# A state-space layer and a mixture of experts on one core: the normalised rows change from channel-major to token-column-major

### Which function is being tuned?

```
# x: (8, 1024, 256); A, C: 256 channels x 32 complex modes
xh = layernorm(x)
K[d, l] = 2 * Re(sum_n C[d, n] * exp(dtA[d, n] * l))        # one long filter for each channel
y = causal_convolution(xh, K)                                # over l, per channel and batch
x = x + layernorm(gelu(y) @ W.T + b)
h = gelu_tanh(layernorm(x) @ w1[e] + b1[e])                  # 1024 tokens for each of 8 experts
x = x + layernorm(h @ w2[e] + b2[e])
```

### Which lines change?

`xn` becomes `[p, half, column, 128 channels]`: the 128 channels of a half lie next to each other, the 64 columns of a channel 128 elements apart. All that writes and reads `xn` follows. The carried states `z` go from `(chunk, q, k, batch)` to `(q, k, chunk, batch)`, and the two adds that form them become one. The Toeplitz matrices of a group are loaded in two halves, the upper first, and `within` takes the upper half of the channels first. In the feed-forward the second tile's residual and statistics go in two pairs; some matmuls whose result is not used, which keep the clock, are added or moved.

```diff
-        z = big[:, 0:(C - 1) * D].rearrange("p (s c q k b) -> p s c q k b", s=2, c=C - 1, q=GQ, k=2)
+        z = big[:, 0:(C - 1) * D].rearrange("p (s q k c b) -> p s q k c b", s=2, c=C - 1, q=GQ, k=2)
...
-              "xn": ctx.enter_context(nc.sbuf_tensor("xn", [P, D, CB], F32)),
+              "xn": ctx.enter_context(nc.sbuf_tensor("xn", [P, KD, CB, P], F32)),
...
+        PER = P // GC
+
+        def channels(g):
+            return xn[:, g // PER, :, g % PER * GC:g % PER * GC + GC]
...
-                src = bass.AP(io["kpad"].tensor, g * (GC * 2 * P), [[1, P], [2 * P, GC], [1, P]])
-                sp.dma_start(toeps_full[g % 2], src).then_inc(toep_in[g % 2], 16)
+                for h in (1, 0):
+                    src = bass.AP(io["kpad"].tensor, (g * GC + h * HC) * 2 * P, [[1, P], [2 * P, HC], [1, P]])
+                    sp.dma_start(toeps_full[g % 2][:, h * HC:h * HC + HC], src).then_inc(toep_in[g % 2][h], 16)
...
-                    last = act.activation(xn[:, :, c * B + b], xraw[:, b, c], ACT.Identity,
+                    last = act.activation(xn[:, :, c * B + b], xraw[:, b, c].rearrange("p (h d) -> p h d", h=KD), ACT.Identity,
                                           scale=rstd[:, b, c:c + 1], bias=nmr[:, b, c:c + 1])
...
-                act.activation(xn[:, g * GC + j:(g + 1) * GC:J], psY[:, j], ACT.Gelu,
+                act.activation(channels(g)[:, :, j:GC:J], psY[:, j].rearrange("p q c -> p c q"), ACT.Gelu,
                                scale=1.0 / K_SCALE).then_inc(gelu_done, 1)
...
-                act.activation(xg[:, g % 2, 0], xn[:, g * GC:g * GC + HC], ACT.Copy).then_inc(x_hi, 1)
+                act.activation(xg[:, g % 2, 0], channels(g)[:, :, 0:HC].rearrange("p c d -> p d c"), ACT.Copy).then_inc(x_hi, 1)
...
                             last = pe.matmul(psZ[N * j:N * j + N, q // HQ, at:at + SB],
                                              tin[:, i % 2, q % 2, k, N * j:N * j + N],
-                                             xn[:, g * GC + J * q + j, 0:SB],
+                                             channels(g)[:, 0:SB, J * q + j],
                                              start=True, stop=True, skip_group_check=True)
...
-                pe.wait_ge(toep_in[g % 2], 16 * (g // 2) + 16)
-                pe.wait_ge(x_lo, g + 1)
+                pe.wait_ge(toep_in[g % 2][1], 16 * (g // 2) + 16)
                 for j in range(J):
                     if g >= 1:
                         pe.wait_ge(gelu_done, J * g - J + j + 1)
+                    for q in range(HQ, GQ):
+                        pe.matmul(psY[:, j, q], toeps_full[g % 2][:, J * q + j], channels(g)[:, :, J * q + j],
+                                  start=(q == HQ), stop=False, skip_group_check=True)
+                pe.wait_ge(toep_in[g % 2][0], 16 * (g // 2) + 16)
+                pe.wait_ge(x_lo, g + 1)
+                for j in range(J):
                     for q in range(HQ):
-                        for n, (tk, xk) in enumerate(TERMS):
+                        for tk, xk in TERMS:
                             last = pe.matmul(psY[:, j, q], toeps[g % 2][:, J * q + j, :, tk], xg[:, g % 2, xk, J * q + j],
-                                             start=(q == 0 and n == 0), stop=False, skip_group_check=True)
-                    for q in range(HQ, GQ):
-                        last = pe.matmul(psY[:, j, q], toeps_full[g % 2][:, J * q + j], xn[:, g * GC + J * q + j],
-                                         start=False, stop=False, skip_group_check=True)
+                                             start=False, stop=False, skip_group_check=True)
...
+            def keep_clock_of_k(g, n):
+
+                pe.wait_ge(k_lo, g)
+                for _ in range(n):
+                    pe.matmul(psK[:, P:512], sh["wp"][:, 0, 0, 0:P], sh["wp"][:, 0].rearrange("p k d -> p (k d)")[:, 0:512 - P],
                               start=True, stop=True, skip_group_check=True)
...
             def turned_states(g):
+                if g == G - 1:
+                    keep_clock_of_k(g, 5)
                 turn(g, 0)
                 for i in range(ROUNDS):
-                    if i == 0 and 1 <= g < G - 1:
+                    if i == 0 and g >= 1:
                         kernel_values(g)
...
-                    for k in range(2):
-                        parts = sprod[:, h, k].rearrange("p (q e) (c b) -> p q e c b", e=2, b=B)
-                        to = z[:, g % 2, :, h * HQ:h * HQ + HQ, k].rearrange("p c q b -> p q c b")
-                        tt(to, parts[:, :, 0], parts[:, :, 1], ALU.add).then_inc(scale_step, 1)
+                    parts = sprod[:, h].rearrange("p k q c -> p k (q c)").rearrange("p k (q e c) -> p k q e c", e=2, c=SB)
+                    to = z[:, g % 2, h * HQ:h * HQ + HQ].rearrange("p q k c b -> p k q (c b)")
+                    tt(to, parts[:, :, :, 0], parts[:, :, :, 1], ALU.add).then_inc(scale_step, 1)
...
-                tt(xg[:, g % 2, 1], xn[:, g * GC:g * GC + HC], xg[:, g % 2, 0], ALU.subtract).then_inc(x_lo, 1)
+                tt(xg[:, g % 2, 1], channels(g)[:, :, 0:HC].rearrange("p c d -> p d c"), xg[:, g % 2, 0], ALU.subtract).then_inc(x_lo, 1)
...
-                        tile = sh["xn"][:, h * P:(h + 1) * P, bass.ds(c * B + e, 1)].rearrange("p d o -> p (d o)")
+                        tile = sh["xn"][:, h, bass.ds(c * B + e, 1)].rearrange("p o d -> p (o d)")
                         last = pe.transpose(ps_yT[:, r, h, t], tile, ident)
...
-            keep_clock(20)
+            keep_clock(25)
...
-                add_z(1, 1)
+                residual(1, 1, 0)
                 lower(0, 0, 1)
-                x1_stats(1, 1)
+                residual(1, 1, 1)
```

More of the change, by code:

```diff
@@ L156, in mixer @@
         k_done, k_hi, k_lo, k_stored, toep_in, toep_used = (
-            sem("k_done"), sem("k_hi"), sem("k_lo"), sem("k_stored"), [sem("toep_in0"), sem("toep_in1")], sem("toep_used"))
+            sem("k_done"), sem("k_hi"), sem("k_lo"), sem("k_stored"), [[sem(f"toep_in{k}{h}") for h in range(2)] for k in range(2)], sem("toep_used"))
         turned, tin_ready, z_ready, scale_step, rec_step, y_ready, gelu_done = (
@@ L160, in mixer @@
             sem("gelu_done"))
-        SCALE_STEPS, REC_STEPS, TRIG_STEPS, MAG_STEPS = 6, 3 * (C - 2), 5, 7
+        SCALE_STEPS, REC_STEPS, TRIG_STEPS, MAG_STEPS = 4, 3 * (C - 2), 5, 7
         EARLY, LATE, WEIGHTS_AT, SCALING_AT, CARRIES_AT = 28, 17, 14, 24, 34
         xn = sh["xn"]
+        PER = P // GC
+        def channels(g):
+            return xn[:, g // PER, :, g % PER * GC:g % PER * GC + GC]
         ident = sh["const"][:, C_ID:C_ID + P]
@@ L256, in normalise @@
                     pool.wait_ge(nmr_ready, SEGMENT_OF[b] + 1)
-                    last = ts(xn[:, :, c * B + b], xraw[:, b, c], rstd[:, b, c:c + 1], nmr[:, b, c:c + 1],
+                    last = ts(xn[:, :, c * B + b], xraw[:, b, c].rearrange("p (h d) -> p h d", h=KD), rstd[:, b, c:c + 1], nmr[:, b, c:c + 1],
                               ALU.mult, ALU.add)
@@ L269, in magnitudes @@
                     if k == 6 and g >= 4:
-                        pool.wait_ge(scale_step, SCALE_STEPS * (g - 3) + 3)
+                        pool.wait_ge(scale_step, SCALE_STEPS * (g - 3) + 2)
                     tt(mag[:, g % 2, :, P - 2 * n:P - n], mag[:, g % 2, :, P - n:P],
@@ L469, in states @@
                 if i % 2 == 0 and g >= 1:
-                    pe.wait_ge(scale_step, SCALE_STEPS * (g - 1) + 3 * (i // 2) + 1)
+                    pe.wait_ge(scale_step, SCALE_STEPS * (g - 1) + 2 * (i // 2) + 1)
                 for q in range(2 * i, 2 * i + 2):
@@ L505, in keep_clock @@
                     pe.matmul(psZ[:, 0], sh["wp"][:, 0, 0, 0:P], sh["wp"][:, 0].rearrange("p k d -> p (k d)"),
+                              start=True, stop=True, skip_group_check=True)
+            def keep_clock_of_k(g, n):
+                pe.wait_ge(k_lo, g)
+                for _ in range(n):
+                    pe.matmul(psK[:, P:512], sh["wp"][:, 0, 0, 0:P], sh["wp"][:, 0].rearrange("p k d -> p (k d)")[:, 0:512 - P],
                               start=True, stop=True, skip_group_check=True)
@@ L515, in between @@
                             last = pe.matmul(psY[:, j, q, B:CB], tabs[g % 3][rows, k, q],
-                                             z[rows, g % 2, :, q, k, :], start=False,
+                                             z[rows, g % 2, q, k].rearrange("p c b -> p (c b)"), start=False,
                                              stop=(q == GQ - 1 and k == 1), skip_group_check=True)
@@ L550, in _ @@
                 if there(g + 1):
-                    if g + 1 == G - 1:
-                        kernel_values(g + 1)
                     turned_states(g + 1)
@@ L624, in scaled @@
                     if g >= 1:
-                        dve.wait_ge(scale_step, n - SCALE_STEPS + 3 * h + 3)
+                        dve.wait_ge(scale_step, n - SCALE_STEPS + 2 * h + 2)
```

(32 more changed lines are left out.)

### What does the profiler show before the change?

The page is one execution under the profiler, slowest core; times in us unless marked ns, Lnnn a source line. Parts: engine busy times, 40 slices in busy tenths (PEclk is TensorE's granted clock), DMA queues, the critical chain, the costliest instruction groups (busy, mean ns, idle before and its releaser), DMA issues.

```text
span 628.2 us, 15190 instructions
## 1 busy us (share of the span) xinstructions
PE 545.4 (87%) x6067; PEld 413.3 (66%) x6067; DVE 513.0 (82%) x1245; ACT 402.7 (64%) x676; POOL 150.7 (24%) x205
## 2 busy tenths in 40 slices
PE   2105199999999879999999999999999999999995
PEld 1004188888887546777777777777777777776674
DVE  4998999999984878778878878888888888888455
ACT  2779457777335376766767676676676766767652
POOL 1798422220000212222022121130212212212101
PEclk9655689999999999999999999999999999999998
DMA  6900425545595411122232223204313323100112
GB/s 219 349 27 1 112 68 135 138 133 142 140 258 192 170 34 52 50 102 75 103 101 68 77 87 116 76 33 135 110 34 101 90 87 103 43 9 26 34 35 68
DMA packets 71938, 61.76 MB, mean 98 GB/s; under 512 B 1920, under 2 KB 69696, under 8 KB 71872
## 3 DMA queue, kind: packets, MB, share of 16 engines
q1 hardware_dynamic: 71872, 60.83, 31.4%
HBM read 52.17 MB, written 8.65 MB: 97 GB/s over the span
## 4 chain that ended last, share of the span: by engine, by line
PE 61%; DVE 4%; ACT 1%; POOL 1%; issue 0%; DVEq 0%; POOLq 0%
PE ps_f L1186 25%; PE ps_a L1169 25%; PE ps_z L1148 6%; PE ps_yT L1137 2%; PE ps_hT L1158 2%; POOL rstd_c L963 1%; DVE xres L1309 1%; DVE stats_c L1315 1%; ACT big L1005 1%; DVE hT L1345 0%; DVE stats_c L1275 0%; DVE zproj L1269 0%; DVE big L1288 0%; ACT a L1022 0%; DVE big L1341 0%
## 5 line engine op out<-in xcount | busy, mean ns | idle before, releaser
L1186 PE MATMUL ps_f<-big,a 128*128 128x256 f16 x1536 | 187.3, 273 | 0.0
L1169 PE MATMUL ps_a<-hT,big 128*128 128x512 f16 x768 | 186.2, 379 | 0.1
L1186 PEld LDWEIGHTS ps_f<-big,a 128*128 128x128 f16 x1536 | 150.9, 98 | 28.3
L1022 ACT ACTIVATE a<-ps_a,b_now 128x512 f16<-128x512 f32 x128 | 88.0, 687 | 121.1 <-PE ps_a L1169 120.6
L1350 DVE TENSOR_TENSOR a<-big,a 128x512 f16<-128x512 f32 x128 | 87.1, 689 | 72.2 <-ACT big L1025 71.8
L963 POOL TENSOR_TENSOR rstd_c<-var,minus_half_c 128x4 f32<-128x4 f32 (+1 forms) x51 | 61.8, 1211 | 336.3 <-DVE var L1257 336.3
L1169 PEld LDWEIGHTS ps_a<-hT,big 128*128 128x128 f16 x768 | 75.0, 98 | 64.5 <-DVE hT L1345 0.4
L1025 ACT ACTIVATE big<-ps_a,b_now 128x512 f32<-128x512 f32 x128 | 87.2, 681 | 0.0
L442 PE MATMUL psT<-constants,tab 128*128 128x128 f32 x96 | 19.0, 330 | 52.7 <-DVE tab L613 43.2
L442 PEld LDWEIGHTS psT<-constants,tab 128*128 128x128 f32 x96 | 12.1, 163 | 57.3 <-DVE tab L613 43.9
L1148 PE MATMUL ps_z<-wp,yT 128*128 128x256 f16 x384 | 47.2, 273 | 1.1 <-DVE zproj L1269 0.6
(11 more groups left out here) (194 smaller groups left out, 866.3 us busy)
## 6 DMA issues: line engine op xcount, KB each, us to landing
big<-in_L_ffn_w_dram SPq DMA_DIRECT2D x16, 1024.0 KB, 5.2
big<-in_L_attn_x_dram SPq DMA_DIRECT2D x8, 1024.0 KB, 12.1
big<-kpad SPq DMA_DIRECT2D x4, 2048.0 KB, 10.2
temps<-kpad SPq DMA_DIRECT2D x4, 2048.0 KB, 10.2
trig<-in_L_attn_x_dram SPq DMA_DIRECT2D x16, 512.0 KB, 5.4
out_dram<-big SPq DMA_DIRECT2D x15, 512.0 KB, 2.9
b<-in_L_ffn_b_dram SPq DMA_DIRECT2D x8, 128.0 KB, 4.6
kpad<-big SPq DMA_DIRECT2D x32, 4.0 KB
```

The costliest lines, as they stand in the source:

```text
L1022: act.activation(a16[:, k % 2, 0, f], ps_a[:, f % A_BANKS], ACT.Gelu_apprx_tanh, scale=1.0 / W_SCALE, bias=b)
L1169: last = pe.matmul(ps_a[:, f % A_BANKS], w1[k // 2][:, wk, h, f * P:(f + 1) * P], hT[:, k % 2, xk, h].rearrange("p t n -> p (t n)"), start ...
L1186: last = pe.matmul(ps_f[:, r, t], a16[:, k % 2, ak, f, tokens], w2[k // 2][:, wk, f], start=(t == 0 and f == 0 and n == 0), stop=(t == 1 a ...
```

### How fast was the old version?

| | |
|---|---|
| median of 3 runs | 633.14 us (632.11 to 633.55) |
| the profiled execution | 630.11 us, span 628.2 us |
| busy share of the span | PE 87%, DVE 82%, ACT 64%, POOL 24% |
| busy in 0 to 110 us | PE 46.27, DVE 96.39, ACT 67.89, POOL 58.44 us |
| busy in 130 to 160 us (the groups) | PE 28.19, DVE 28.66, ACT 21.99 us |
| busy in 260 to 628 us (the experts) | PE 360.78, DVE 289.36, ACT 244.89 us |
| chain that ended last, from 201 us on | PE 61% of the span, DVE 4%, ACT 1%, POOL 1% |

### What happened to the run time?

The kernel now needs 7.6% more time.

The changed kernel takes 681.98 us (676.68 to 682.53) against 633.14 us: 1.0757 of the time before, 95% interval 1.0727 to 1.0787. Its profiled execution has a span of 674.9 us. Beside the later experiments the kernel before took 632.14 us, the median of its 11 runs at an undisturbed clock; 8 further runs at a lower granted clock took 641 to 650 us and are left out.

What follows compares the result with a forecast made beforehand. Bounds: VectorE, ScalarE and GpSimd to 95 us, TensorE and VectorE to 200 us, then TensorE alone. Terms: -5 - 4 - 3.5 - 1 + 6 = -7.5 us, near 626 us; range 609 to 646, 0.56 for faster.

Steps and rivals of the forecast that it cites:

- the price of the strides: Strided reads of the normalised rows by matmuls and splits, and GELU's strided writes and PSUM reads, were to add 6 us.
- a doubling of the state matmuls: In the groups, the strided moving operand doubles the state matmuls: 1024 x 20 ns, 20 us on TensorE, giving 646 us.
- the strided weight load, 251 ns: A weight load on TensorE, 251 ns, taken as showing that strides are not free there; 6 us counted for strides.
- 5 us from normalising in runs of 512 B: Before the groups: ScalarE writes normalised tiles in runs, 794 to 594 ns, 48 times; 5 of 9.6 us counted as saved.
- 4 us from the single add and the halved Toeplitz loads: In the groups: two 422 ns adds become one of about 620 ns, 16 times, and 1.9 us idle loads shrink; 4 us saved.
- 3.5 us from tiles read in sequence: Last stage: four transposed tiles of normalised rows take 0.44 instead of 0.55 us, 32 times; 3.5 us off the bounding engine.
- 1 us at the entry of the last stage: Handling the residual in two halves was to save about 1 us at the entry of the last stage.

### Why was the prediction wrong?

The main cause: in the new layout the 56 values that a state matmul reads lie exactly 512 B apart, and the four matmuls of a round, one for each 32 columns of the array, start 4 B from each other. Read in this way the state matmuls take 58 instead of 20 ns each, and while a burst of 32 runs (1.85 instead of 0.60 us) VectorE and ScalarE hardly get on with their own reads and writes. With these reads alone put in sequence the changed kernel took 634.0 us instead of 682; with these reads alone put 512 B apart the kernel before took 675.1 us instead of 632.1.

- *That the time falls, by 7.5 us to 626.* It rose to 682 us. The step that failed is the price of the strides. The prediction put 6 us for all of them; measured, they cost 54.5 us (682.0 us, against 627.5 us with the state matmuls, GELU and the two splits, which cut 32-bit rows into 16-bit halves, reading and writing in order). 48.0 us of that are the state matmuls, 6.5 us GELU and the splits (medians of kernels whose single runs differ by up to 9 us).
- *That a doubling of the state matmuls, 20 us on a TensorE without slack, to 646 us, is the strongest way to the other side.* It was the right operand, too small a price and the wrong path. By themselves they grew nearly threefold: 1024 x 38 ns is 39 us of TensorE. But TensorE had some slack: with 16 B between the values they grew by 11 ns each, 11 us in all, TensorE was busy 59.8 of the 60 us from 110 to 170 instead of 56.1, and the kernel took 630.4 us, no more than before. What the prediction did not think of is what the state matmuls do to the others. VectorE's recurrence took 19.0 us more in its adds (96 x 198 ns) and 18.7 us more in its products (48 x 390 ns), ScalarE's table copies 16.4 us more (32 x 511 ns). The growth lies in those that met a burst: the medians of the adds and products stayed at 293 and 426 ns (292 and 425 before). VectorE was the fuller engine in the groups, busy 57.2 of these 60 us before and 58.1 after the change, when TensorE was busy 53.3. So most of the loss probably came by VectorE; no run takes TensorE's own share apart from it.
- *That the strided weight load, 251 ns, shows what a stride costs.* It is no measure of this. It is read at 256 B by one stream; the state matmuls are four streams on four column groups at 512 B. With 16 or 496 B between values a burst took 1.0 us and held up nobody, and the kernel took 630.4 and 630.0 us. The Trainium skill (Advanced Engine Details and Errata, SBUF Cachelines) says that an access in another line of 16 B each time pays a penalty. The runs agree as to the 0.4 us that a burst grows when its values lie 16 B apart; the other 0.85 us of a burst at 512 B, and the standstill of the other engines, come on top of that, and there the measurement decides.
- *5 us from normalising in runs of 512 B.* ScalarE's row fell as forecast, and in undisturbed pieces it takes 0.59 us. The path did not: VectorE is over 90% busy from 54 to 80 us either way, and TensorE does nothing from 62 to 70 us. With the strides undone the first carried part started 1.0 us earlier. The term counted time on an engine that was not the last one.
- *4 us from the single add and the halved Toeplitz loads.* The add was mis-sized: the two adds of 0.42 us overlapped, and a pair took 0.97 or 0.70 us; the single add takes 0.90 or 0.63 us, so the 16 of them save about 1.1 us and not 3.5. The idle time of the matmuls within a chunk, 2.0 us of TensorE from 95 to 195 us, is gone, but it came back elsewhere: with the strides undone the state matmuls and the turning of the tables wait 5.7 us in place of 4.1. TensorE idles 6.2 us of these 100 us, against 6.1 before, with the same number of matmuls, and from the first carried part to the last stage it is 110.9 us in both: no gain.
- *3.5 us from tiles read in sequence and 1 us at the entry of the last stage.* Their sum held: the last stage took 422.5 instead of 426.9 us, four of these tiles 0.44 instead of 0.55 us, and the weight load of one 141 instead of 254 ns. No run takes the two terms apart.

That GELU set the pace, ScalarE's largest growth (18 to 69 us busy), was ruled out: with GELU reading and writing in order the changed kernel took 682.5 us, and the copies of the tables stood through the bursts in its place; and the kernel before, with its own GELU, lost 43 us by the reads of the state matmuls alone. Without slow bursts beside it strided GELU takes 1.06 us, against 0.59 in order.

What stays open is what makes this read so dear. In the two kernels that lost time the step is 512 B and the four matmuls of a round start 4 B apart; in the others the steps are 4, 16 and 496 B and the starts 256 or 512 B, 512 B and 16 B apart. The step alone, or the step together with the four close starts, fits all of them.

### What carries over to other kernels?

Before a layout puts the values of a matmul's moving operand a fixed distance apart, look at that distance, and at how far apart the matmuls that run side by side start: 512 B with starts 4 B apart cost this kernel 48 us, 16 B with starts 512 B apart and 496 B with starts 16 B apart nothing that could be seen in its time. A row of another length than 512 B is a thing to try; it leaves the starts where they are, and it was not run here. When unchanged instructions of other engines get longer, put the timeline beside the means: here the long ones ended with a burst on TensorE, and that named the culprit at once, where the sums by line pointed at GELU. And ask which engine is the fuller one: 11 us more of TensorE's work went unnoticed in the time, the hold-ups of VectorE did not.

### What did the runs show of the hardware?

- A burst of 32 32-bit matmuls on four column groups, 56 columns each, took 0.60 us with moving values next to each other, 1.00 us at 16 B, 1.02 us at 496 B and 1.85 us at 512 B. Only the last held up VectorE and ScalarE (a product of 0.42 us took 2.03, a copy of 0.60 us took 2.00). The starts of the four groups differed too (256 or 512 B, 512 B, 16 B and 4 B apart), so the step is not shown to be the only condition. Whether 256 B or 1024 B do the same was not tried.
- The matmuls within a chunk read 512 B apart too, one after another over the whole array, and held up nobody. One group's 32 of them and its 48 16-bit ones took 5.24 us in the changed kernel and 5.25 us in the kernel before, where the values lie next to each other. They ask for 64 values in 119 ns and a slow state matmul for 56 in 58 ns, so it may be the column groups or the lower rate that spares them.
- A split of 1024 values took 1.06 us on ScalarE and 1.21 us on VectorE with values in sequence, 2.02 and 1.94 us at 512 B, with no slow burst beside it.
